# One row region per expert over all batches, with 136 expert tiles in two lists of 72 and 64

### What is the reference?

```python
x = x + _L0_gnn_ref(_layernorm(x, axis=-1), adj, L0_gnn_W_t, L0_gnn_b_t, L0_gnn_W_h, L0_gnn_theta)
x = x + _L0_ffn_ref(_layernorm(x, axis=-1), L0_ffn_Wg, L0_ffn_bg, L0_ffn_W1, L0_ffn_b1, L0_ffn_W2, L0_ffn_b2)

# _L0_gnn_ref, per batch
    norm = jnp.power(in_degrees + 1e-06, -0.5)[..., None]
    f_hom = jnp.einsum('bnm,bmd->bnd', adj, jnp.einsum('bnd,de->bne', x, theta) * norm) * norm
    gate = jax.nn.sigmoid(jnp.einsum('bnd,de->bne', x, W_t) + b_t)
    out = jax.nn.elu(gate * f_hom + (1.0 - gate) * jnp.einsum('bnd,de->bne', x, W_h))

# _L0_ffn_ref: top 2 of 8 experts for each row
    topk_scores, topk_idx = jax.lax.top_k(jnp.einsum('bsd,ed->bse', x, Wg) + bg, 2)
    # ... softmax of the two scores gives combine
    for e in range(8):
        h = jax.nn.relu(jnp.einsum('bsd,hd->bsh', x, W1[e]) + b1[e])   # 128 -> 512
        y = jnp.einsum('bsh,dh->bsd', h, W2[e]) + b2[e]                # 512 -> 128
        out = out + combine[..., e:e + 1] * y
```

### Which lines change?

The rows of an expert now have one region over all eight batches. The first list has 72 tiles (nine turns): those of the first five batches that are full, expert by expert. The second list has 64 tiles over 16 segments: for each expert what the first list left of the first five batches, then for each expert the rest of its region, the partly filled last tile with it. There are 136 tiles, or 17 turns, instead of 144, or 18. The pads behind the last row of each region are written once instead of once for each group. The scatters of the last two batches stand among the first 56 sends instead of the first 64. Results of the first five batches are read back after 11 turns, as before, and the loads of turn 12, not 13, follow that wait.

The names of the new functions: `shifted` divides counts by 128, `ends_of` is a prefix sum, `reached`, `stepped` and `counted` are passes over tiles x segments. In the diff the removed `tile_table` is left out, since it stands above.

```diff
@@ -44,27 +44,28 @@
...
     TOK = B * N
-    G = 2
-    GB = [B - B // 2 + 1, B // 2 - 1]
-    B0 = GB[0]
-    first_batch = [0, B0, B]
+    B0 = B - B // 2 + 1
     REG = TOK + P
...
     SPARE = NE
-    GT = [K * N * n // P + SPARE for n in GB]
-    first_tile = [0, GT[0], GT[0] + GT[1]]
-    TILES = first_tile[G]
+    R = 8
+    TILES = K * TOK // P + SPARE
+    TURNS = TILES // R
+    FULL_TURNS = (K * N * B0 // P - (NE - 1)) // R
+    FULL = FULL_TURNS * R
+    REST = TILES - FULL
+    SEG = 2 * NE
+    TURN1 = -(-(K * N * B0 // P + NE - 1) // R)
+    C_TURN = TURNS - B0
     ROW = D + 2
...
-    routed = nc.dram_tensor("routed", (G * GROWS + SPARE * P, ROW), F32, kind="Internal").ap()
-    expert_out = nc.dram_tensor("expert_out", (K * TOK + (G * NE + SPARE) * P, D), F32, kind="Internal").ap()
+    routed = nc.dram_tensor("routed", (GROWS + SPARE * P, ROW), F32, kind="Internal").ap()
+    expert_out = nc.dram_tensor("expert_out", (K * TOK + (NE + SPARE) * P, D), F32, kind="Internal").ap()
...
@@ -332,20 +335,22 @@
...
-            write_pads(0)
-            group_routed(0)
-            sp.wait_ge(spares_written, 16 * SPARE)
+            sp.wait_ge(tables_ready, 1)
+            batches_routed(B0)
             sp.wait_ge(hom_ready, 2 * (B - 1))
...
             sp.dma_start(b2_sb, b2).then_inc(s_bias, 16)
-            with sp.Fori(1, TURN1 - 2) as i:
+            with sp.Fori(1, FULL_TURNS - 2) as i:
                 load_turn(i)
-            write_pads(1)
-            with sp.Fori(TURN1 - 2, TURN1) as i:
+            write_pads()
+            with sp.Fori(FULL_TURNS - 2, FULL_TURNS) as i:
                 load_turn(i)
-            group_routed(1)
-            with sp.Fori(TURN1, C_TURN) as i:
+            sp.wait_ge(tables_ready, 2)
+            batches_routed(B)
+            sp.wait_ge(pads_written, 16 * NE)
+            sp.wait_ge(spares_written, 16 * SPARE)
+            with sp.Fori(FULL_TURNS, C_TURN) as i:
                 load_turn(i)
...
@@ -514,13 +516,12 @@
...
-            LATE_TURNS = TURN1 - 3
-            every = LATE_TURNS * R // (2 * K * T)
-            pad_ids(1)
+            LATE_TURNS = FULL_TURNS - 2
+            LATE = 2 * K * T
             for t in range(LATE_TURNS * R):
                 send(t, t % R)
-                if (t + 1) % every == 0 and t // every < 2 * K * T:
-                    late(t // every)
+                for n in range(t * LATE // (LATE_TURNS * R), (t + 1) * LATE // (LATE_TURNS * R)):
+                    late(n)
             with pool.Fori(LATE_TURNS, TURNS) as i:
...
@@ -706,7 +707,7 @@
...
-            run_tiles(pe, tile_step, -2, beside, (TURN1,), lambda i: pe.wait_ge(tables_ready, 2))
+            run_tiles(pe, tile_step, -2, beside, (FULL_TURNS,), lambda i: pe.wait_ge(tables_ready, 2))
...
                 link(dve.tensor_reduce(slot_f[:, :, :], place_k[:, :, :, :], AX_X, ALU.add))
-                dve.tensor_scalar(slot[:, par, :, :], slot_f[:, :, :], group_at[:, cols(b, 1)], None, ALU.add
-                                  ).then_inc(slots_ready, 1)
+                dve.tensor_copy(slot[:, par, :, :], slot_f[:, :, :]).then_inc(slots_ready, 1)
+            def shifted(out, counts, plus):
+                link(dve.tensor_scalar(count_i[:, 0:NE], counts, float(plus), None, ALU.add))
+                link(dve.tensor_scalar(count_i[:, 0:NE], count_i[:, 0:NE], 7, None, ALU.logical_shift_right))
+                link(dve.tensor_copy(out, count_i[:, 0:NE]))
+            def ends_of(out, lengths, n):
+                upto_n = tiles_upto[:, 0:n, 0:n]
+                link(dve.tensor_tensor(upto_n, upto[:, 0:n, 0:n],
+                                       lengths.rearrange("p (o f) -> p o f", o=1).broadcast_to((P, n, n)), ALU.mult))
+                link(dve.tensor_reduce(out, upto_n, AX_X, ALU.add))
+            def rows_of_segments(n, starts):
+                link(dve.scalar_tensor_tensor(row_of[:, 0:n], starts, float(P), region[:, 0:n], ALU.mult, ALU.add))
+            def reached(tiles, n, ends):
+                at = reach[:, 0:tiles * n].rearrange("p (t e) -> p t e", e=n)
+                iota = tile_iota[:, 0:tiles].rearrange("p (t o) -> p t o", o=1).broadcast_to((P, tiles, n))
+                link(dve.tensor_tensor(at, iota, ends.rearrange("p (o e) -> p o e", o=1).broadcast_to((P, tiles, n)),
+                                       ALU.is_ge))
+            def stepped(tiles, n):
+                at = reach[:, 0:tiles * n].rearrange("p (t e) -> p t e", e=n)
+                link(dve.tensor_tensor(at, at, row_step[:, 0:n].rearrange("p (o e) -> p o e", o=1
+                                                                          ).broadcast_to((P, tiles, n)), ALU.mult))
+            def counted(out, tiles, n):
+                link(dve.tensor_reduce(out, reach[:, 0:tiles * n].rearrange("p (t e) -> p t e", e=n), AX_X, ALU.add))
+            def entries_of(mine, tiles):
+                link(dve.scalar_tensor_tensor(tile_row[:, 0:tiles], tile_iota[:, 0:tiles], float(P),
+                                              tile_row[:, 0:tiles], ALU.mult, ALU.add))
+                dve.tensor_scalar(tab_w2[:, mine], tile_e[:, 0:tiles], float(NE - 1), float(H), ALU.min, ALU.mult)
+                dve.tensor_scalar(tab_e[:, mine], tile_e[:, 0:tiles], float(NE - 1), float(P), ALU.min, ALU.mult)
+                dve.tensor_scalar(tab_row[:, mine], tile_row[:, 0:tiles], row_of[:, 0:1], None, ALU.add
+                                  ).then_inc(tables_ready, 1)
+            def full_table(parts):
                 fresh()
                 if 0 in parts:
+                    dve.wait_ge(slots_ready, B0)
+                    link(dve.tensor_tensor(whole[:, :], next_row[:, B0 * NE:(B0 + 1) * NE], region[:, 0:NE],
+                                           ALU.subtract))
+                    shifted(whole[:, :], whole[:, :], 0)
                 if 1 in parts:
+                    ends_of(whole_end[:, :], whole[:, :], NE)
                 if 2 in parts:
+                    link(dve.tensor_tensor(from_tile[:, 0:NE], whole[:, :], whole_end[:, :], ALU.subtract))
+                    rows_of_segments(NE, from_tile[:, 0:NE])
+                    link(dve.tensor_tensor(row_step[:, 0:NE - 1], row_of[:, 1:NE], row_of[:, 0:NE - 1], ALU.subtract))
+                    link(dve.memset(row_step[:, NE - 1:NE], 0.0))
                 if 3 in parts:
+                    reached(FULL, NE, whole_end[:, :])
                 if 4 in parts:
+                    counted(tile_e[:, 0:FULL], FULL, NE)
                 if 5 in parts:
+                    stepped(FULL, NE)
                 if 6 in parts:
+                    counted(tile_row[:, 0:FULL], FULL, NE)
                 if 7 in parts:
+                    entries_of(slice(0, FULL), FULL)
+            def rest_table(parts):
+                fresh()
+                b0_tiles, all_tiles = n_tiles[:, 0:NE], n_tiles[:, NE:SEG]
+                if 0 in parts:
+                    dve.wait_ge(slots_ready, B)
+                    dve.tensor_copy(pad_at[:, :], next_row[:, B * NE:(B + 1) * NE]).then_inc(pad_at_ready, 1)
+                    link(dve.tensor_tensor(b0_tiles, next_row[:, B0 * NE:(B0 + 1) * NE], region[:, 0:NE],
+                                           ALU.subtract))
+                    shifted(b0_tiles, b0_tiles, P - 1)
+                    link(dve.tensor_tensor(all_tiles, next_row[:, B * NE:(B + 1) * NE], region[:, 0:NE],
+                                           ALU.subtract))
+                    shifted(all_tiles, all_tiles, P - 1)
+                if 1 in parts:
+                    link(dve.tensor_tensor(taken[:, :], whole[:, :], whole_end[:, :], ALU.subtract))
+                    link(dve.tensor_scalar(taken[:, :], taken[:, :], float(FULL), 0.0, ALU.add, ALU.max))
+                    link(dve.tensor_tensor(from_tile[:, 0:NE], taken[:, :], whole[:, :], ALU.min))
+                    link(dve.tensor_copy(from_tile[:, NE:SEG], b0_tiles))
+                    link(dve.tensor_tensor(n_tiles[:, :], n_tiles[:, :], from_tile[:, :], ALU.subtract))
+                    ends_of(tiles_end[:, :], n_tiles[:, :], SEG)
+                if 2 in parts:
+                    link(dve.tensor_tensor(n_tiles[:, :], n_tiles[:, :], tiles_end[:, :], ALU.subtract))
+                    link(dve.tensor_tensor(from_tile[:, :], from_tile[:, :], n_tiles[:, :], ALU.add))
+                    rows_of_segments(SEG, from_tile[:, :])
+                    link(dve.tensor_scalar(row_of[:, SEG:SEG + 1], tiles_end[:, SEG - 1:SEG], -float(P), float(GROWS),
+                                           ALU.mult, ALU.add))
+                    link(dve.tensor_tensor(row_step[:, :], row_of[:, 1:SEG + 1], row_of[:, 0:SEG], ALU.subtract))
+                if 3 in parts:
+                    reached(REST, SEG, tiles_end[:, :])
+                if 4 in parts:
+                    counted(tile_e[:, 0:REST], REST, SEG)
+                if 5 in parts:
+                    stepped(REST, SEG)
```

(92 more changed lines are left out.)

### What does the profiler show before the change?

The page is one execution under the profiler, slowest core; times in us unless marked ns, Lnnn a source line. Parts: engine busy times, 40 slices in busy tenths (PEclk is TensorE's granted clock), DMA queues, the critical chain, the costliest instruction groups (busy, mean ns, idle before and its releaser), DMA issues.

```text
span 553.4 us, 15915 instructions
## 1 busy us (share of the span) xinstructions
PE 493.2 (89%) x4050; PEld 461.4 (83%) x4051; DVE 362.5 (66%) x1300; ACT 337.7 (61%) x1169; POOL 340.4 (62%) x365
## 2 busy tenths in 40 slices
PE   3799997996979798997899999999999999999950
PEld 1497987794958687797899999999999999999940
DVE  2686998584959768777675555555445456767745
ACT  5546987784949677676665555555556555555620
POOL 3120628787788878787767777777554554444540
PEclk9799999897989999899999999999999999999995
DMA  8998466645475730265587888888877799999738
GB/s 340 419 330 337 147 245 211 228 157 189 156 246 195 249 123 23 82 193 169 145 231 223 229 223 230 226 224 233 246 209 207 202 296 280 292 295 302 259 131 320
DMA packets 65191, 125.09 MB, mean 226 GB/s; under 512 B 10752, under 2 KB 32512, under 8 KB 60928
## 3 DMA queue, kind: packets, MB, share of 16 engines
q1 hardware_dynamic: 55152, 102.47, 60.3%
q0 software_dynamic: 8704, 17.97, 9.0%
q10 hardware_dynamic: 1296, 4.19, 1.9%
HBM read 100.85 MB, written 23.75 MB: 225 GB/s over the span
## 4 chain that ended last, share of the span: by engine, by line
PE 62%; POOL 15%; issue 9%; DVE 5%; ACT 5%; DMA 3%; DVEq 0%; SPq 0%; POOLq 0%; ACTq 0%; PEldq 0%
PE bank L676 22%; PE bank L688 22%; PE bank L594 10%; POOL routed L455 7%; PE bank L579 3%; PE bank L666 3%; POOL rstd L437 2%; POOL norm_rstd L424 2%; POOL norm_rstd L417 2%; ACT z_sb L766 1%; DMA adj_sb<-expert_out 1%; PE bank L544 1%; ACT het_gate L753 1%; DVE col_sum L969 1%; PE bank L565 1%
## 5 line engine op out<-in xcount | busy, mean ns | idle before, releaser
L508 POOL DMA_INDIRECT expert_out<-adj_sb x144 | 138.5, 962 | 92.8 <-ACT adj_sb L868 65.8
L455 POOL DMA_INDIRECT routed<-payload,slot x128 | 134.8, 1053 | 51.4 <-issue 40.5
L676 PE MATMUL bank<-w_sb,adj_sb 128*128 x1152 | 152.9, 276 | 3.1 <-ACT x_t L717 1.8
L688 PE MATMUL bank<-adj_sb 128*128 128x128 f32 x1152 | 152.3, 275 | 0.9 <-ACT adj_sb L864 0.9
L676 PEld LDWEIGHTS bank<-w_sb,adj_sb 128*128 128x128 f32 x1152 | 140.0, 192 | 4.2 <-issue 3.9
L688 PEld LDWEIGHTS bank<-adj_sb 128*128 128x128 f32 x1152 | 140.2, 192 | 1.1 <-ACT z_sb L766 1.1
L594 PEld LDWEIGHTS bank<-f_hom,adj_sb 128*128 128x128 f32 x1024 | 128.8, 201 | 12.7 <-issue 6.9
L594 PE MATMUL bank<-f_hom,adj_sb 128*128 128x128 f32 x1024 | 132.9, 287 | 2.9 <-DVE f_hom L1163 2.9
L868 ACT ACTIVATE adj_sb<-adj_sb 128x128 f32<-128x128 f32 x144 | 57.9, 402 | 119.1 <-DVE adj_sb L1192 115.8
L1203 DVE TENSOR_SCALAR adj_sb<-bank,adj_sb 128x128 f32<-128x128 f32 x288 | 87.7, 346 | 48.5 <-PE bank L688 44.8
L874 ACT ACTIVATE adj_sb<-bank,adj_sb 128x128 f32<-128x128 f32 x288 | 87.6, 354 | 0.9 <-PE bank L688 0.9
(11 more groups left out here) (116 smaller groups left out, 519.5 us busy)
## 6 DMA issues: line engine op xcount, KB each, us to landing
adj_sb<-in_w1b_t SPq DMA_DIRECT2D x144, 258.0 KB
adj_sb<-in_adj_t SPq DMA_DIRECT2D x32, 1024.0 KB, 6.7
adj_sb<-routed SPq DMA_DIRECT2D x144, 65.0 KB
adj_sb<-expert_out SPq DMA_DIRECT2D x14, 512.0 KB
x<-in_x SPq DMA_DIRECT2D x8, 512.0 KB, 5.5
x_t_sb<-in_x_t SPq DMA_DIRECT2D x8, 512.0 KB, 4.8
out<-x ACTq DMA_DIRECT2D x7, 512.0 KB, 4.8
expert_out<-adj_sb POOLq DMA_INDIRECT x144
```

What stands on the lines that cost most here:

```text
L455: pool.indirect_dma_start(routed[:, :], bass.IndirectOffsetOnAxis(ap=slot[:, par, k, t:t + 1], axis=0), payload[:, par, k, t, :], None).th ...
L508: pool.indirect_dma_start(expert_out[:, :], bass.IndirectOffsetOnAxis(ap=dest[:, s:s + 1], axis=0), y_out[:, s, :], None).then_inc(returne ...
L676: m = pe.matmul(bank[6 + (c + 1) % 2][:, 0:D], h_t[:, (c + 1) % 2, j * P:(j + 1) * P], w2_sb[:, cols(col + j * D, D)], start=(j == 0), sto ...
L688: m = pe.matmul(bank[2 * ((c + 1) % 2) + half][:, j * P:(j + 1) * P], w1[:, (c + 1) % R, n * P:(n + 1) * P], rt_t[:, (c + 1) % 2, :], star ...
```

### How long did it take before?

| | |
|---|---|
| time, median of 3 runs | 556.77 us (554.65 to 557.44) |
| span of the profiled execution | 553.4 us |
| PE busy | 493.2 us (89%) |
| DVE / ACT / POOL busy | 362.5 / 337.7 / 340.4 us |
| first and last tile's transpose (L666) start | 248.4 and 527.0 us |
| matmuls of the expert layers, L676 and L688 | 152.9 and 152.3 us, 1152 each |
| expert sends L508 / scatters L455 on POOL | 138.5 us x144 / 134.8 us x128 |
| PE clock granted, by slice, in the tile stage | 9 tenths or more |

### What did the forecast say?

The prediction took TensorE to bound the kernel from the first expert tile on. Its terms, -15.1 + 3 + 1 = -11 us, gave 545.8 us, range 542.5 to 550 us.

### Did it help?

New time over old: 0.984, so faster.

The changed kernel takes 547.72 us (median of 4 runs, 545.81 to 548.84) against 556.78 us before; the ratio is 0.984, 95% interval 0.981 to 0.987. It is faster by 9.1 us, or 1.6%. The profiled execution has a span of 546.5 us, 6.9 us shorter than that of before.

The account below looks back on a forecast made before the run.

Parts of the forecast that it names:

- eight tiles fewer at TensorE's cadence: Tile stage: TensorE takes 1.885 us per tile, spare ones too, so eight fewer tiles save 15.1 us.
- VectorE's second table: Turn 1: the table of 1024 instead of 448 elements makes the turn about 19 us instead of 15.1; charged 3 us.
- The pass durations of the sum: Second table on VectorE: each of four passes over 1024 elements estimated at 1.23 us.
- the slack: Turn 1: allowance taken off VectorE's about 19 us against 15.1 us, leaving a charge of 3 us.
- GpSimd was forecast to lag by some 6 us: First 56 sends: 32 scatters among them cost GpSimd 1.99 us per tile against 1.89, a lag of some 6 us.
- the ring of eight output buffers: Outputs waiting for GpSimd's sends: eight buffers, 15 us, claimed to hold the lag of some 6 us.
- The strongest way to no gain: Scatters' lag and landing delay tile 72, output ring blocks VectorE: 10 us lost, ending at 556 us; within 0.5% had chance 0.04.
- The load queue's wait until 11 turns of outputs have returned to HBM: Load queue: the wait for 11 returned turns stands one turn closer to the load behind it; charged 1 us.

### Why the prediction came out near, and where it was off

The main cause of the outcome: eight tiles fewer at TensorE's cadence. The prediction put them at 8 x 1.885 = 15.1 us. With eight spare tiles put back into the changed kernel it took 562.6 us instead of 547.7 us, 14.8 us more (in its trace this contains 0.3 us for a wider table and 0.6 us less at a wait that moved back by a turn). So the tile stage is bound by TensorE, the spare tiles cost as much as full ones, and the saving lies on the path that sets the end.

What was given back is, for the larger part, VectorE's second table, which it computes between the tiles of turn 1. Tiles are timed here by VectorE's add of b2, one for each tile. The table covers 64 tiles x 16 segments = 1024 elements instead of 56 x 8 = 448. The prediction charged 3 us for it; the trace shows 4.1 us (tile 8 to tile 16: 19.6 us instead of 15.5 us). With the long table alone put into the kernel before, its turn grew by 3.5 us and the kernel by 3.3 us (1.4 to 4.3); with the changed kernel's table spread over two turns its stretch fell to 16.1 us and the kernel to 545.1 us from 547.7 us. The pass durations of the sum were right, 1.22 us measured for 1.23 us estimated, and the turn was put at about 19 us where it took 19.6 us; eleven small operations came in, not about nine. The term that was mis-sized is the slack. The prediction compared 19 us of VectorE's turn with TensorE's 15.1 us, an increase of 3.9 us, and then took off another 0.9 us for slack. But the comparison had already used the slack up. In the trace VectorE waits for 2.7 us of that turn before the change and for 1.4 us after it; its time without waits rises from 12.7 to 18.3 us, by 5.5 us, of which 1.4 us vanish in waits and 4.1 us remain. Nor was TensorE held up there before: nine tiles follow each other in 17.06 us (transposes at 275.84 and 292.90 us), with no wait recorded. In the changed kernel it waits, as its timeline shows for two tiles (the profile names no releaser for the first, and VectorE's relu, L1267, for the second):

```profile
286.84 1.15 PE L677 MATMUL bank<-w_sb,adj_sb 128*128 x8 [1.08 <-issue]
...
298.65 1.15 PE L677 MATMUL bank<-w_sb,adj_sb 128*128 x8 [0.75 <-DVE adj_sb L1267]
```

The duration of the pass agrees with the Trainium skill, "VectorE: DVE Perf Modes", section "The TRN2 errata — SBUF-src ops pay a fixed extra latency per instruction": an fp32 tensor_tensor add takes (N + 151) / 0.96 ns for N elements, an estimate of 1.224 us for 1024, 0.891 us for 704 and 0.624 us for 448. This case's traces have 1.22, 0.89 and 0.61 us, so the rule agrees to within some 2%, here for a comparison in place of the add.

GpSimd was forecast to lag by some 6 us, when 32 scatters go among 56 sends instead of 64, and the ring of eight output buffers to hold that. The ring held it, and the lag was smaller: in the changed kernel the send of a tile starts 2.7 us after ScalarE has finished its output at tile 16 and 5.4 us at tile 52 (3.1 and 3.4 us before the change). Still, from tile 16 to tile 52 both kernels take 68.0 us, no wait of VectorE between 300 and 440 us is put down to a returned output, and the last scatter is issued at 381.89 us, well ahead of the load of tile 72 at 394.37 us. With the table spread over two turns the lag reached 6.5 us at tile 52, and these tiles took 68.6 us. The strongest way to no gain, which was built on that lag, did not occur.

The load queue's wait until 11 turns of outputs have returned to HBM, one turn nearer to the loads behind it, was charged at 1 us. The load after the result loads goes out at 443.12 us, the one before them at 436.97 us, a gap of 6.2 us instead of 1.9 us, and its transpose waited 0.28 us:

```profile
436.97 0.33 SPq L322 DMA_DIRECT2D adj_sb<-routed  x1
...
441.00 0.81 SPq L334 DMA_DIRECT2D adj_sb<-expert_out  x2
443.12 0.34 SPq L322 DMA_DIRECT2D adj_sb<-routed  x1
...
446.59 0.33 PE L667 MATMUL bank<-ident,adj_sb 128*128 128x128 f32 x1 [0.28 <-DMA adj_sb<-routed]
```

Tiles 92 to 96 take 8.5 us instead of 7.9 us. With 18 turns again, as in the kernel with eight spare tiles more, the transpose doesn't wait and these tiles take 8.0 us. So the term is 0.6 us.

In all, -11 us was forecast and -9.1 us measured. With the measured sizes the sum is -15.1 + 4.1 + 0.6 = -10.4 us; the other 1.3 us stay open. The changed kernel with eight spare tiles more is 5.7 us (4.0 to 7.1) slower than the kernel before, the kernel before with the long table 2.9 us by its ratio (1.4 to 4.3); the intervals overlap, so up to some 3 us of other costs of the new lists may exist or not (0.9 us of it is the longer table turn, 19.9 us against 19.0 us). Two places in the traces look like such costs and are not shown to be. One is the start of the tile stage. The profiled changed kernel is 1.9 us later at tile 0 and loses 1.6 us more up to tile 8, with TensorE's clock partly at the lower of its two levels (1.2 and 2.4 GHz) after a wait of 1.36 us for ScalarE; windows of the changed kernel, PE alone, then clock, DMA share, GB/s:

```profile
249.00:253.00 4.00, 2.54 (x14) 0.79 1.01 377
253.00:257.00 4.00, 4.00 (x30) 0.78 0.24 84
...
261.00:265.00 4.00, 3.38 (x16) 0.57 0.37 99
```

With eight spare tiles more, and the same work of TensorE up to that point, the clock stays up, and tile 8 is reached at 277.0 us, as before the change (277.15 us):

```profile
249.00:253.00 4.00, 3.19 (x26) 1.00 0.79 273
253.00:257.00 4.00, 3.44 (x31) 1.00 0.17 58
...
261.00:265.00 4.00, 4.00 (x39) 1.00 0.46 129
```

With the table spread over two turns it dips again, and tiles 0 to 8 take 23.4 us as in the changed kernel:

```profile
249.00:253.00 4.00, 3.39 (x18) 0.65 0.87 320
...
261.00:265.00 4.00, 4.00 (x26) 0.65 0.40 79
```

So the new lists don't force the lower clock. But it came in two of three profiles with the new lists and in neither of the two with the old ones, and five executions can't tell whether the change makes it more likely. The mean clock of whole executions overlaps as well: 0.950 to 0.964 in fifteen with the old lists (the kernel before, and it with the long table; mean 0.960), 0.954 to 0.964 in twelve with the new ones (mean 0.957). Some of the open 1.3 us may lie here; that is not shown. The later start alone is no sign of the change: the kernel before with the long table reached tile 0 at 257.3 us with the clock up. The other place is the pads. The eight writes and the table reads around them hold the load queue for 7.7 us (360.12 to 367.78 us) and TensorE waits 0.80 us, while the profiled kernel before lost only 0.23 us. But the kernel before with the long table, whose pads are where they were, lost 1.02 us there, and the three profiles with moved pads lost 0.80 to 1.05 us, so the profiles give no sign that moving the pads cost anything. No run moved the pads alone.

### What carries over to other kernels?

A saved unit of work is worth the bounding engine's cadence only if the bookkeeping that makes the saving possible fits into the other engines' waits: add up the longest busy path of the helper engine in the very turn where the new work stands, and compare it with the cadence tile by tile. Such a comparison has already used up the helper's waits, so nothing more is to be taken off for slack. Work that has several turns until it is needed should be spread over them; here the table was computed in turn 1 and first read for the load of tile 72, issued at about the add of tile 64, and spreading it over two turns took its stretch from 19.6 to 16.1 us.

### What did the runs show of the hardware that was not expected?

TensorE's granted clock at the same point of nearly the same program differed from one execution to the next: between 249 and 257 us it was 0.78 to 0.79 in the profile of the changed kernel and 1.00 in that with eight spare tiles more, where TensorE has the same work up to there. Executions of one kernel spread by 3 to 6 us (538.8 to 544.8 us of span for the kernel with the table spread over two turns), so a single pair of profiles, which gave -6.9 us here, is no measure of a change whose medians differ by -9.1 us.

An indirect DMA of 128 rows occupies GpSimd for 0.96 us, and from 300 to 380 us one starts 1.26 us after the other (1.25 to 1.27), whether it scatters from a slot list or sends a tile. So 1.5 of them per tile of 1.89 us left GpSimd without a real gap, and 1.57 per tile made it fall behind, by 2.7 us from tile 16 to tile 52, which the ring of eight buffers took up.
